# Edge weights multiplied by ScalarE tile by tile, and edge terms staged through PSUM, in a graph-network kernel

## What was changed

In the weighted layer the multiply by the edge weight moves from VectorE (one 128x512 instruction per group) to ScalarE (eight 128x64 instructions per group, each with the tile's weights as scale). In the relu_q layer ScalarE first copies the edge terms (128x512) from the records into one of two further banks of PSUM, and VectorE's add reads that bank in place of the records. `g2` keeps its instructions.

```diff
+    ps_q = [psum[:, 2 * WIN + 512 * (k + 1):2 * WIN + 512 * (k + 2)] for k in range(2)]
...
             def edge_terms(i, q):
-                r3 = rows[q].rearrange("p (j f) -> p j f", f=D)
                 dve.wait_ge(s_g[q], i * (16 * G) + 16 * G)
-                if weighted:
-                    v.tensor_tensor(r3, r3, fields(q, R_W, 1).to_broadcast([P, G, D]), ALU.mult).then_inc(s_row, 1)
-                else:
-                    v.tensor_tensor(r3, r3, fields(q, R_Q, D), ALU.add).then_inc(s_row, 1)
+                dve.wait_ge(s_q, i * RG + (q + 1))
+                v.tensor_tensor(rows[q], rows[q], ps_q[q % 2], ALU.add).then_inc(s_row, 1)
...
-                    if (weighted or relu_q) and q + 1 < groups + after:
+                    if relu_q and q + 1 < groups + after:
                         edge_terms(i + (q + 1) // RG, (q + 1) % RG)
...
-            if weighted or relu_q:
+            if relu_q:
                 edge_terms(0, 0)
...
         @block.scalar
         def _(act):
-            if relu_q:
-                def step(i, groups=RG):
-                    for q in range(groups):
-                        act.wait_ge(s_row, i * RG + (q + 1))
-                        nc.scalar.activation(rows[q], rows[q], ACT.Relu).then_inc(s_msg, 1)
+            def edge_terms(i, q):
+                n = i * RG + q
+                if q % LG == 0:
+                    act.wait_ge(s_ld[q // LG], i * 16 + 16)
+
+                wait_earlier(act, s_row, n - 1)
+                nc.scalar.copy(ps_q[q % 2].rearrange("p (j f) -> p j f", f=D), fields(q, R_Q, D)).then_inc(s_q, 1)
+
+            def messages(i, q):
+                act.wait_ge(s_row, i * RG + (q + 1))
+                nc.scalar.activation(rows[q], rows[q], ACT.Relu).then_inc(s_msg, 1)
+
+            def weights(i, q):
+                act.wait_ge(s_g[q], i * (16 * G) + 16 * G)
+                for j in range(G):
+                    at = slice(j * D, (j + 1) * D)
+                    last = nc.scalar.mul(rows[q][:, at], rows[q][:, at], fields(q, R_W, 1)[:, j, :])
+                last.then_inc(s_row, 1)
+
+            def step(i, groups=RG, after=RG):
+                for q in range(groups):
+                    if weighted:
+                        weights(i, q)
+                    elif relu_q:
+                        if q + 1 < groups + after:
+                            edge_terms(i + (q + 1) // RG, (q + 1) % RG)
+                        messages(i, q)
+            if weighted or relu_q:
+                if relu_q:
+                    edge_terms(0, 0)
                 peeled(act, TURNS, step)
-                step(TURNS, REST)
+                step(TURNS, REST, 0)
```

More of the change, by code:

```diff
@@ L1082, in gather_layer @@
     s_g, s_hot = ([sem(f"{name}_{n}{q}") for q in range(RG)] for n in ("g", "hot"))
-    s_const, s_places, s_begun, s_mm, s_row, s_msg, s_add = (
-        sem(f"{name}_{n}") for n in ("const", "places", "begun", "mm", "row", "msg", "add"))
+    s_const, s_places, s_begun, s_mm, s_q, s_row, s_msg, s_add = (
+        sem(f"{name}_{n}") for n in ("const", "places", "begun", "mm", "q", "row", "msg", "add"))
     recg = rec.rearrange("(g p j) w -> p g (j w)", p=P, j=G)
```

## What the kernel has to compute

```python
# layer 0: the gathered row is multiplied by the edge's weight
msg = transformed[src, rel_type] * norm
agg = segment_sum(msg, dst)
# layer 1: an edge term (edge attributes times a weight matrix) is added, then relu
Y = relu(concat([H[src], Xe], axis=1) @ M_W.T + M_b)
Z = segment_sum(Y, dst)
# layer 2: the gathered row alone
out = segment_sum(transformed2[src, rel_type], dst)
```

## Baseline

| what | value |
|---|---|
| time, median of 3 runs | 28425.32 us (28407.99 to 28443.9) |
| the profiled execution's own time | 28451.67 us |
| its span | 28449.9 us |
| PE busy | 14672.1 us (52%) |
| PE weight loads busy | 12313.3 us (43%) |
| DVE busy | 10381.3 us (36%) |
| ACT busy | 2480.6 us (9%) |
| POOL busy | 15775.4 us (55%) |

### One profiled run, no edit

One profiled execution on the slowest core, in us unless ns is written; L12 is line 12 of the kernel. 1 busy time (PEld: TensorE's weight loads), 2 busy tenths in 40 slices (PEclk: granted clock), 3 DMA queues, 4 the chain that ended last, 5 costly groups with the idle time before them and its releaser, 6 DMA issues. The chain is left out here.

```text
span 28449.9 us, 259974 instructions
## 1 busy us (share of the span) xinstructions
PE 14672.1 (52%) x74513; PEld 12313.3 (43%) x74514; DVE 10381.3 (36%) x14927; ACT 2480.6 (9%) x6161; POOL 15775.4 (55%) x16724
## 2 busy tenths in 40 slices
PE   3555554455555555555555565555555533333336
PEld 1233332355555554555555545555555422222236
DVE  7666666322222222222222222222222333333346
ACT  2000000000000000000000010000000012121237
POOL 3666666555555554555555525555555466666667
PEclk6555555555555555555555565555555566666668
DMA  2222222111111111111111121111111122222237
GB/s 97 78 79 80 79 78 61 48 45 45 43 45 45 43 45 41 45 43 45 43 44 43 45 93 45 43 45 45 43 45 43 43 70 70 70 70 69 70 118 244
DMA packets 977824, 1768.43 MB, mean 62 GB/s; under 512 B 330709, under 2 KB 439157, under 8 KB 977221
## 3 DMA queue, kind: packets, MB, share of 16 engines
q1 hardware_dynamic: 467604, 1113.69, 12.1%
q0 software_dynamic: 506528, 652.41, 9.9%
q10 hardware_dynamic: 3600, 1.13, 0.0%
HBM read 1263.51 MB, written 502.56 MB: 62 GB/s over the span
## 5 line engine op out<-in xcount | busy, mean ns | idle before, releaser
L1211 PE MATMUL psum<-arena 128*128 128x64 f32 x38112 | 8531.7, 404 | 6918.5 <-issue 6797.0
L1211 PEld LDWEIGHTS psum<-arena 128*128 128x128 f32 x38112 | 8659.0, 328 | 7511.0 <-issue 7435.1
L1115 POOL DMA_INDIRECT arena<-table,arena x6352 | 6035.4, 950 | 5533.0 <-DMA arena<-rec 3380.6
L1157 DVE TENSOR_TENSOR arena<-arena,psum 128x1024 f32 x1191 | 1455.1, 1222 | 12356.1 <-remote 10396.2
L1115 POOL DMA_INDIRECT arena<-ptable,arena x3176 | 3025.3, 953 | 2736.9 <-DMA arena<-rec 1744.3
L706 POOL DMA_INDIRECT rec<-arena x3125 | 3001.7, 961 | 2178.5 <-issue 1828.5
L1276 POOL DMA_INDIRECT rec<-arena x3176 | 3054.3, 962 | 1985.9 <-issue 993.6
L1138 DVE TENSOR_TENSOR arena<-psum,arena 128x2048 f32<-128x2048 f32 x1191 | 2720.0, 2284 | 0.0
L483 PE MATMUL psum<-arena 128*128 128x196 bf16 (+1 forms) x4375 | 1378.0, 428 | 2164.1 <-DVE arena L614 1258.3
L1364 PE MATMUL psum<-arena 128*128 x6352 | 1014.9, 323 | 2541.4 <-ACT arena L1336 1544.5
L1364 PEld LDWEIGHTS psum<-arena 128*128 128x128 bf16 x6352 | 742.8, 117 | 2781.5 <-issue 2623.8
(11 more groups left out here) (216 smaller groups left out, 10354.0 us busy)
## 6 DMA issues: line engine op xcount, KB each, us to landing
arena<-rec SPq DMA_DIRECT2D x297, 1408.0 KB
arena<-rec SPq DMA_DIRECT2D x440, 488.0 KB
arena<-in_edge SPq DMA_DIRECT2D x625, 232.0 KB
arena<-rec SPq DMA_DIRECT2D x400, 352.0 KB
arena<-table,arena POOLq DMA_INDIRECT x6352
rec<-arena POOLq DMA_INDIRECT x6301
table<-arena SPq DMA_DIRECT2D x196, 512.0 KB
arena<-ptable,arena POOLq DMA_INDIRECT x3176
```

Of the source, the lines that this page charges most:

```text
L1115: nc.gpsimd.indirect_dma_start(rows[q][:, j * D:(j + 1) * D], None, tab, bass.IndirectOffsetOnAxis(ap=idx[:, j, field:field + 1], axis=0)) ...
L1157: v.tensor_tensor(sums, sums, ps[q % 2], ALU.add).then_inc(s_add, 1)
L1211: last = nc.tensor.matmul(ps[q % 2][:, bass.ds(ats[j] + h * D, D)], hot[q % HB][:, at:at + P], rows[q][:, j * D:(j + 1) * D], start=False, ...
```

## Forecast, written ahead of the run

The prediction took TensorE's own stream to set the pace, its instructions seemingly supplied too slowly while GpSimd gathers, with VectorE and ScalarE bounding nothing. It summed 28425 - 50 + 100 to about 28475 us, range 28360 to 28850.

## On the chip

About level: a run takes 0.3% more time than it did.

The changed kernel takes 28532.91 us (median of 34 runs) against 28443.85 us (34 runs) for the kernel before: ratio 1.003, 95% interval 1.0025 to 1.0036, so slower by some 89 us. That lies in the class with a chance of 0.42 (slower by over 0.2%), not in the likeliest (0.45, within 0.2%). ScalarE's busy time rises from 2480.6 to 3475.1 us and VectorE's falls from 10381.3 to 10136.2 us.

The account below looks back on a forecast made before the run.

Parts of the forecast that it names:

- VectorE and ScalarE bound nothing; the moved work is off the path: Gather layers: 5615, 5669 and 5653 us with weight, edge term or neither, so the moved work doesn't set their length.
- The freed waits of TensorE bring up to 55.5 us: g0: taking 397 multiplies from VectorE also removes TensorE's waits for them, worth 55.5 us at most.
- ScalarE's added instructions cost some 100 us in g0: g0: ScalarE fetches about ten more instructions a group; if instructions explain a 54 us layer difference, some 100 us longer.
- They cost by fetching instructions while TensorE is starved of them: Gather layers: TensorE's instruction supply lags while GpSimd gathers; ScalarE's fetches taking turns there would cost up to 400 us.
- g1, the relu_q layer, gains 30 us of added time for its copy, less up to 30 for running ahead: g1: two or three more ScalarE instructions a group add some 30 us; the copy running ahead saves 0 to 30.
- -50: g0: the sum's term for TensorE's freed waits for VectorE, in us.
- +100 (for g0): g0: the sum's term for ScalarE's added instructions, in us.

## Looking back

### Why the prediction was right or wrong

The time (28532.91 us for a forecast of 28475, range 28360 to 28850) came out, and so did the direction: slower had a chance of 0.42, faster 0.13. The likeliest class, within 0.2%, had 0.45 and did not come. The reason given was only partly right, and that the sum lay near is luck: one of its terms had the wrong sign, the other was over twice too large, and the two errors offset each other.

Two words are needed. In the three gather layers GpSimd issues 32 gathers in a row, one each 1.25 us; I call them a burst. Some 15 us after a burst's first gather TensorE, which until then does a group's products in 7.6 us, falls to single matmuls at multiples of 0.7 us, until some 4.5 us after the last gather; I call that the stall. A period of four groups, with one burst and one stall, lasts some 57 us.

- *VectorE and ScalarE bound nothing; the moved work is off the path.* Right as to busy time. But off the path is not without effect: VectorE's multiply acted on TensorE by way of GpSimd.
- *The freed waits of TensorE bring up to 55.5 us.* This step failed. The waits went, and g0, the weighted layer, got longer. With the multiply left out on every engine, and nothing else changed, g0 took 5580.8 us against 5553.2 us: a loss of 27.6 us. The cause: a gather that GpSimd began while VectorE multiplied with two inputs in SBUF ended 0.82 us after the multiply's end, up to 1.46 us after its own start in place of 0.95 us. When that hit the fourth gather of a burst, the stall began mostly at 17 to 18.5 us after the burst's first gather in place of 15 us, so TensorE got more done ahead of it. In the kernel before 27 of 90 stalls of g0 were late (behind 16.3 us), 24 of them with such a fourth gather, and a period with a late stall took 54.4 us in place of 57.0 us. That is 2.7 us each, about 73 us gained; part of it was lost again in the other periods, which were longer (57.05 us) than they are with no multiply at all (56.56 us), as I read it by TensorE's waits for VectorE. After the change no stall is late. Putting a 0.58 us iota between the third and fourth gather of each burst of the changed kernel moved practically every stall of g0 behind 16.3 us and made g0 some 123 us shorter. It turned the whole from 0.3% slower to 0.2% faster than the kernel before (the latter on a second chip, each against the kernel before on its own).
- *ScalarE's added instructions cost some 100 us in g0.* That they cost is right, the size too large: from none to one instruction per group g0 went from 5580.8 to 5592.9 us, from one to eight to 5620.0 us, so 39.2 us, the larger part of g0's loss. What about them costs is open; their number and ScalarE's busy time per group rose together.
- *They cost by fetching instructions while TensorE is starved of them.* Not shown, and the trace speaks against it. Over 4000 us of g0 in the kernel before the DMA view has two kinds of queue, the gathers and the loads, and none for instructions:

```profile
q0 software_dynamic: 72872, 74.76, 10.6%
q1 hardware_dynamic: 37488, 102.37, 7.5%
```

On the page of the whole execution the two queues for instructions moved 55 and 37 packets before the change, and 55 and 38 after it, for some 3600 more ScalarE instructions run.
- *g1, the relu_q layer, gains 30 us of added time for its copy, less up to 30 for running ahead.* It got 16.0 us longer. The prediction took the add to stay as it was; but the add now reads its second input from PSUM in place of SBUF, and with that the held gathers went. Late stalls went from 20 of 90 to none; periods with the stall at 15 us got shorter, 57.52 to 57.06 us. I didn't run g1's half alone, so how the 16 us divide is argued, not shown.

In sum, the slowdown has two causes in g0 and a third share in g1. The multiply's leaving VectorE costs 27.6 us, as the stalls that began late are gone. ScalarE's work on the rows costs 39.2 us, 12.1 us for the first instruction and 27.1 us for the other seven. Together that is g0's 66.8 us; g1 adds 16.0 us. The forecast of +50 us for the kernel against +89 us measured was a sum of -50 and +100 (for g0) that should have read +27.6 and +39.2, with +16.0 for g1, to which the sum gave nothing though the text gave it 30. Each layer's time is that of one execution, and layers with the same code differ by up to 8 us between executions, so the 12.1 and the 16.0 us are the least certain of these.

### What to carry to other kernels

An engine with idle time can still set the pace through what it shares with another: before moving an "off the path" instruction, look at whether rows of a second engine last longer when they start during it (the maximum of one line, 1463 ns for gathers with a median of 947 ns, is enough to raise the question). Where a resource stalls periodically, compare periods of the same kernel with each other; here the two kinds of period, 54.4 and 57.0 us, stood in the trace of the kernel before. Splitting an instruction into eight on an idle engine wasn't free here: g0 took 27.1 us more with eight ScalarE instructions per group than with one, though TensorE hardly waited for either.

### What the runs showed of the hardware that I had not expected

A VectorE instruction with two SBUF inputs (128x512, 0.68 us) holds an indirect gather that GpSimd begins during it until 0.82 us after its own end, in all 160 cases with more than 0.15 us still to run except those that began within 0.05 us of its start.

While GpSimd issues indirect gathers one each 1.25 us, TensorE runs freely for 15 us and is then slowed to rows at multiples of about 0.7 us, with nothing in the trace that it waits for, at a granted clock of 0.50 (1.2 GHz) before and during it; it recovers some 4.5 us after the last gather has ended. VectorE is hit too: in g2 a group whose last product starts 7.4 us after a burst's first gather has its window add 2.5 us later in place of 0.6, and one whose last product starts at 15 us has it 30 us later. So TensorE's finished work reaches VectorE late as well. ScalarE's eight multiplies run through in 2.02 us within a stall. What fills up after 15 us, and why a hold of 0.4 us on the fourth gather moves the start of the stall by 2 to 3 us while a delay of the whole burst leaves it at 15.2 to 15.3 us, stays open. The Trainium skill, "Runtime: NRT & Kernel Launch", section "Instruction fetch mechanics", says that a sequencer fetches its instructions by its own DMA queue; no fetch shows in 4000 us of g0, where the stall comes in every period, so that alone does not explain the stall.
